# A transformer layer on one core: mask added to landed bias pairs by GpSimd, six score stacks, and two activations kept in DRAM

## What was changed

- The mask product on TensorE is gone. GpSimd adds the mask, as a number, to each pair of bias blocks in `prob` once it has landed, and VectorE's score step waits for that.
- `stack` holds six heads in place of four, and SyncE issues its transfers, by a table of slots.
- `xin` has one buffer in place of two. The adapted input with its bias row goes to DRAM (`kept_x`), and comes back into `tok` ahead of the residual sum.
- The value ahead of the last normalisation goes to DRAM (`kept_y`). Its statistics, scale and offset, rotation and store are done in slots 11 to 39 one batch later; the last batch's stay at its end, stored in four parts. Scale and offset by `gamma` and `beta` are two operations of VectorE in place of one of VectorE and two of GpSimd, and the input's adaptation is two operations in place of three.

```diff
 QK_AT = ((45, 47), (7, 9), (16, 18), (30, 32))
-STACK_AT = (9, 10, 9, 9)
+STACK_AT = ((49, 50, 57, 58), (10, 10, 10, 11), (20, 21, 25, 26), (34, 35, 41, 42))
...
-LOAD_X_AT, STATS_AT, ADAPT_AT, EXPERT_AT = 8, 18, 26, 20
-X_TURN_AT = (36, 38, 40, 42)
+LOAD_X_AT, LOAD_Y_AT, EXPERT_AT = 1, 11, 20
+STATS_AT, ADAPT_AT, X_TURN_AT = (12, 14, 16, 20), (22, 24, 26, 28), (36, 38, 40, 42)
+Y_STATS_AT, AFFINE_AT, ROTATE_AT, STORE_AT = (15, 21, 23, 25), (27, 29, 34, 35), (30, 32, 36, 38), 39
...
-BO_AT, B2_AT, UP_B_AT = (43, 44, 50, 51), (13, 15, 17, 19), (45, 46, 47, 48)
-ROTATE_AT = (57, 59, 61, 62)
+BO_AT, B2_AT, UP_B_AT = (43, 44, 51, 52), (13, 15, 17, 19), (45, 46, 47, 48)
+KEEP_X_AT, X_BACK_AT, KEEP_Y_AT = 53, 50, 57
 MASK_AT = (49, 53, 57, 61)
...
-        mask_eye = sb("mask_eye", [P, P], BF16)
         sel_T = sb("sel_T", [A, A])
-        xin = [sb(f"xin{u}", [P, TB, D]) for u in range(2)]
+        xin = sb("xin", [P, TB, D])
...
-        stack = sb("stack", [P, HG, 2, S], F32R)
+        stack = sb("stack", [P, STACKS, 2, S], F32R)
...
+        def head_in(gg, j):
+
+            h = HG * gg + j
+            return h % STACKS, 64 * (h // STACKS + 1)
+
...
+                def load_stack(gg, j):
+                    place, _ = head_in(gg, j)
+                    h = HG * gg + j
+                    if h >= STACKS:
+                        sp.wait_ge(score_full, 16 * ((h - STACKS) // HG) + 12 + (h - STACKS) % HG + 1)
+                    sp.wait_ge(qk_hi, 2 * gg + 2)
+                    sp.wait_ge(qk_lo, 2 * gg + 2)
+                    for quad, (q, step) in enumerate(((0, 2), (1, 1), (0, 3), (1, 2))):
+                        sp.dma_start(stack[DH * quad:DH * (quad + 1), place, :, :].bitcast(F32),
+                                     parts[DH * j:DH * (j + 1), q:q + step + 1:step, :].bitcast(F32)).then_inc(stack_in[place], 16)
...
+                        for j in range(HG):
+                            for g in range(1, G) if n < B else ():
+                                if s == STACK_AT[g][j]:
+                                    load_stack(G * n + g, j)
+                            if s == STACK_AT[0][j] and c < B:
+                                load_stack(G * c, j)
...
+                        if s == 0 and n == 0:
+                            sp.wait_ge(xin_biased, TB)
+                            sp.dma_start(rows_of(kept_x, 0), xin[:]).then_inc(x_kept, 16)
                         if s == LOAD_X_AT and c < B:
-                            if a >= 0:
-                                sp.wait_ge(o_read, TB * a + TB)
+                            sp.wait_ge(x_kept, 16 * c)
                             load_x(sp, c)
                             load_ada(c)
 
-                            sp.wait_ge(mask_ready, TB * (n + 1))
+                            sp.wait_ge(mask_ready, TB * c)
                             load_mask(sp, c)
-                        if s == 0 and n >= 2:
+                        if s == LOAD_Y_AT and n >= 2:
+                            sp.wait_ge(z_turned, KB * n)
+                            sp.wait_ge(y_kept, 16 * (n - 1))
+                            sp.dma_start(tok[:], rows_of(kept_y, n - 2)).then_inc(y_in, 16)
+                        if s == STORE_AT and n >= 2:
                             sp.wait_ge(out_ready, 2 * TB * (n - 1))
                             sp.dma_start(rows_of(out, n - 2), tok[:]).then_inc(out_done, 16)
+                        if s == X_BACK_AT and n < B:
+                            if a >= 0:
+                                sp.wait_ge(y_biased, TB * n)
+                            sp.wait_ge(x_kept, 16 * c)
+                            sp.dma_start(tok[:], rows_of(kept_x, n)).then_inc(x_back, 16)
+                        if s == KEEP_X_AT and c < B:
+                            sp.wait_ge(xin_biased, TB * c + TB)
+                            sp.dma_start(rows_of(kept_x, c), xin[:]).then_inc(x_kept, 16)
+                        if s == KEEP_Y_AT and 1 <= n < B:
+                            sp.wait_ge(up_read, TB * n)
+                            sp.dma_start(rows_of(kept_y, a), res[:]).then_inc(y_kept, 16)
                         store_split(t)
                         load_split(t)
-                sp.wait_ge(out_ready, 2 * TB * B)
-                sp.dma_start(rows_of(out, B - 1), tok[:]).then_inc(out_done, 16)
-                sp.wait_ge(out_done, 16 * B)
+                for q in range(TB):
+                    sp.wait_ge(out_ready, 2 * (TB * (B - 1) + q + 1))
+                    sp.dma_start(out[B - 1, q * P:(q + 1) * P, :], tok[:, q, :]).then_inc(out_done, 16)
+                sp.wait_ge(out_done, 16 * (B + TB - 1))
...
+                def sines(b, q):
+                    pool.wait_ge(affine, TB * b + q + 1)
+                    if TB * b + q >= 2:
+                        pool.wait_ge(out_ready, 2 * (TB * b + q - 1))
+                    quads, crossed = (t.rearrange("p (n c) -> p n c", c=4) for t in (tok[:, q, :], raw[q % 2][:]))
+                    for h in range(2):
+                        sine = scal[:, b, 4 + 2 * h:5 + 2 * h]
+                        pool.tensor_scalar(crossed[:, :, 2 * h], quads[:, :, 2 * h + 1], sine, None, ALU.mult).then_inc(sined, 1)
+                        pool.tensor_scalar(crossed[:, :, 2 * h + 1], quads[:, :, 2 * h], sine, -1.0, ALU.mult, ALU.mult).then_inc(sined, 1)
 
...
+                def bias_mask(pair):
+
+                    m = 2 * pair
+                    q = m % 16 // HG
+                    pool.wait_ge(bias_in[pair % PAIRS], 16 * (pair // PAIRS + 1))
+                    if m // 16 % G == 0 and m % HG == 0:
+                        pool.wait_ge(mask_ready, TB * (m // SLOTS) + q + 1)
+                    held = prob[:, m % PROBS:m % PROBS + 2, :]
+                    pool.tensor_tensor(held, held, mask_add[:, q:q + 1, :].to_broadcast([P, 2, S]), ALU.add).then_inc(biased, 1)
+
                 for q in range(TB):
...
+                        if s % 2 and 3 <= t and t + 5 < BLOCKS:
+                            bias_mask((t + 5) // 2)
...
-                                    pool.wait_ge(normed, TB * a + q + 1)
-                                    pool.tensor_tensor(tok[:, q, :], tok[:, q, :], row["gamma"][:], ALU.mult).then_inc(gained, 1)
-                                    pool.wait_ge(gained, TB * a + q + 1)
-                                    add_row(tok[:, q, :], tok[:, q, :], "beta", affine)
-                                    pool.wait_ge(affine, TB * a + q + 1)
-                                    quads, crossed = (t[:, q, :].rearrange("p (n c) -> p n c", c=4) for t in (tok, res))
-                                    for h in range(2):
-                                        sine = scal[:, a, 4 + 2 * h:5 + 2 * h]
-                                        pool.tensor_scalar(crossed[:, :, 2 * h], quads[:, :, 2 * h + 1], sine, None, ALU.mult).then_inc(sined, 1)
-                                        pool.tensor_scalar(crossed[:, :, 2 * h + 1], quads[:, :, 2 * h], sine, -1.0, ALU.mult, ALU.mult).then_inc(sined, 1)
+                                    sines(a, q)
                         if c < B:
...
-                def load_stack(gg, j):
-
-                    if gg:
-                        act.wait_ge(score_full, 16 * (gg - 1) + 12 + j + 1)
-                    act.wait_ge(qk_hi, 2 * gg + 2)
-                    act.wait_ge(qk_lo, 2 * gg + 2)
-                    for quad, (q, step) in enumerate(((0, 2), (1, 1), (0, 3), (1, 2))):
-                        act.dma_start(stack[DH * quad:DH * (quad + 1), j, :, :].bitcast(F32),
-                                     parts[DH * j:DH * (j + 1), q:q + step + 1:step, :].bitcast(F32)).then_inc(stack_in[j], 16)
...
-                        gg = t // 16 + 1
-                        if n < B and gg < G * B and 0 <= s % 16 - STACK_AT[gg % G] < HG:
-                            load_stack(gg, s % 16 - STACK_AT[gg % G])
...
+                    place, landed = head_in(gg, j)
                     if q == 0:
-                        te.wait_ge(stack_in[j], 64 * (gg + 1))
-                    if m % SLOTS % 4 == 0 and gg % G == 0:
-                        te.wait_ge(mask_ready, TB * (m // SLOTS) + q + 1)
-                    te.matmul(score[:], stack[:, j, 0, q * P:(q + 1) * P], stack[:, j, 1, :], start=True, stop=False)
-                    te.matmul(score[:], mask_eye[:], mask_add[:, q, :], start=False, stop=True).then_inc(score_full, 1)
+                        te.wait_ge(stack_in[place], landed)
...
+                def affine_norm(dst, src, q, kind, gain, offset):
+
+                    link(v.scalar_tensor_tensor(dst[:, q, :], src[:, q, :], agg[kind][:, q, 0:1], gain[:], ALU.subtract, ALU.mult))
+                    return v.scalar_tensor_tensor(dst[:, q, :], dst[:, q, :], rstd[kind][:, q, :], offset[:], ALU.mult, ALU.add)
...
-                    link(normalise(x, x, q))
-                    link(v.tensor_tensor(x[:, q, :], x[:, q, :], scale_row[:], ALU.mult))
```

(107 more changed lines are left out.)

57 lines of the change are left out of this document (29 added, 28 removed).

## The computation

```python
# per batch: S = 512 tokens, D = 512, 16 heads of 32, FF = 2048
x = relu(f + dt * df(f, A_grid, B_grid))
xa = ln(x) * (1 + scale) + shift                 # scale, shift from the time step
scores = q(xa) @ k(xa).T / sqrt(32) + bias       # bias [16 heads, 512, 512] of each batch
scores = where(mask, -inf, scores)
x = xa + (softmax(scores) @ v(xa)) @ Wo + bo
x = x + gelu2((ln(x) * g2 + beta2) @ W1 + b1) @ W2 + b2
h = gelu(x @ down_W.T + down_b)
h = h @ expert_W[domain].T + expert_b[domain] + emb[domain]
y = ln(h @ up_W.T + up_b + x) * gamma + beta
out = rotate_pairs(y, theta, phi)
```

## Where the time went without the edit

| what | value |
|---|---|
| time, median of 3 | 4931.61 us (4925.1 to 4934.63) |
| the profiled execution's own time | 4909.39 us |
| its span | 4907.6 us |
| granted TensorE clock, mean | 0.934 |
| TensorE busy | 4241.5 us (86%) |
| VectorE busy | 2707.0 us (55%) |
| ScalarE busy | 2027.9 us (41%) |
| GpSimd busy | 914.3 us (19%) |
| DMA | 914.07 MB, mean 186 GB/s |
| chain that ended last, by engine | TensorE 61%, DMA 10%, VectorE 6%, GpSimd 5%, ScalarE 4%, ScalarE's issues 3% |
| chain, stack transfers | 9% of the span, 6.5 us median from issue to landing |

### Profiler output for the unedited kernel

The page is one execution under the profiler, slowest core; times in us unless marked ns, Lnnn a source line. Parts: engine busy times, 40 slices in busy tenths (PEclk is TensorE's granted clock), DMA queues, the critical chain, the costliest instruction groups (busy, mean ns, idle before and its releaser), DMA issues.

```text
span 4907.6 us, 71478 instructions
## 1 busy us (share of the span) xinstructions
PE 4241.5 (86%) x25720; PEld 3084.0 (63%) x25720; DVE 2707.0 (55%) x5272; ACT 2027.9 (41%) x4312; POOL 914.3 (19%) x909
## 2 busy tenths in 40 slices
PE   6993789798988979798988989898989989897977
PEld 3442557575766757575766757575767667575755
DVE  8993445554555555555555555555555555555454
ACT  0002555444444444444444544444444444444431
POOL 0002023303021121303030121203030211213032
PEclk9996999898999989898989989898989999898988
DMA  3225768565656666565756667565767566665633
GB/s 119 104 96 155 209 211 262 173 214 172 215 167 215 198 198 213 172 217 159 239 172 201 190 203 215 176 205 166 232 177 216 166 216 199 199 214 161 212 120 102
DMA packets 399002, 914.07 MB, mean 186 GB/s; under 512 B 46000, under 2 KB 67296, under 8 KB 398656
## 3 DMA queue, kind: packets, MB, share of 16 engines
q1 hardware_dynamic: 315968, 757.39, 47.7%
q10 hardware_dynamic: 82176, 151.06, 12.3%
q0 software_dynamic: 512, 1.05, 0.1%
HBM read 715.94 MB, written 58.79 MB: 158 GB/s over the span
## 4 chain that ended last, share of the span: by engine, by line
PE 61%; DMA 10%; DVE 6%; POOL 5%; ACT 4%; ACTq 3%; issue 3%; SPq 0%; DVEq 0%; POOLq 0%
PE bank L874 41%; DMA stack<-parts 9%; PE bank L944 6%; PE bank L935 4%; PE bank L965 4%; PE bank L936 3%; ACTq L776 3%; ACT probT L741 2%; PE bank L897 1%; POOL res L703 1%; POOL tok L654 1%; PE bank L951 1%; POOL tok L696 1%; DVE prob L1115 1%; DVE stats L542 1%
## 5 line engine op out<-in xcount | busy, mean ns | idle before, releaser
L741 ACT ACTIVATE probT<-bank 128x512 f32<-128x512 f32 x1024 | 607.7, 593 | 1536.7 <-PE bank L944 1532.5
L1115 DVE CUSTOM_DVE_ANT_0 prob<-bank,prob 128x512 f32<-128x512 f32 x1024 | 704.6, 688 | 920.3 <-PE bank L936 904.5
L733 ACT ACTIVATE prob<-prob,low 128x512 f32<-128x512 f32 x1024 | 733.7, 717 | 444.1 <-issue 225.0
L874 PE MATMUL bank<-zT,w 128*128 128x512 f32 x3072 | 798.5, 409 | 22.8 <-issue 19.6
L874 PE MATMUL bank<-w,gparts 128*128 128x512 f32 x3072 | 791.9, 407 | 11.7 <-DVE gparts L1172 11.1
L944 PE MATMUL bank<-ident,prob 128*128 128x128 f32 x4096 | 656.8, 285 | 137.5 <-ACT probT L741 125.1
L935 PE MATMUL bank<-stack 128*128 128x512 f32 x1024 | 521.4, 509 | 280.6 <-DMA stack<-parts 146.4
L944 PEld LDWEIGHTS bank<-ident,prob 128*128 128x128 f32 x4096 | 526.0, 147 | 326.2 <-ACT prob L733 128.1
L874 PEld LDWEIGHTS bank<-zT,w 128*128 128x128 f32 x3072 | 576.2, 190 | 165.2 <-issue 40.6
L874 PEld LDWEIGHTS bank<-w,gparts 128*128 128x128 f32 x3072 | 578.3, 191 | 136.7 <-issue 20.0
L651 POOL TENSOR_TENSOR rstd<-var,minus_half 128x1 f32<-128x1 f32 x192 | 123.3, 646 | 1811.8 <-DVE var L546 1811.7
(11 more groups left out here) (175 smaller groups left out, 5208.1 us busy)
## 6 DMA issues: line engine op xcount, KB each, us to landing
w<-split_w SPq DMA_DIRECT2D x720, 512.0 KB, 4.4
prob<-in_fside_Bx16xSxS SPq DMA_DIRECT2D x512, 512.0 KB, 3.8
stack<-parts ACTq DMA_DIRECT2D x1024, 128.0 KB, 6.5
split_w<-w SPq DMA_DIRECT2D x48, 512.0 KB, 3.6
field<-in_x SPq DMA_DIRECT2D x16, 1024.0 KB, 5.4
x<-total ACTq DMA_DIRECT2D x16, 1024.0 KB, 5.9
xin<-x SPq DMA_DIRECT2D x16, 1024.0 KB, 9.3
out<-tok SPq DMA_DIRECT2D x16, 1024.0 KB, 6.3
```

Source lines behind the costliest of these rows:

```text
L733: act.activation(prob[:, m % PROBS, :], prob[:, m % PROBS, :], ACT.Exp, bias=low[:, i:i + 1], scale=-1.0, accum_out=total[:, gg % 2, i:i + ...
L741: act.activation(probT[:, m % TURNED, :], turned[:], ACT.Copy).then_inc(turn_copied, 1)
L874: mm = te.matmul(dst, stat(hs, k), mov(hm, k), start=start and n == 0, stop=stop and n == count - 1)
L1115: v.tensor_tensor_reduce(prob[:, m % PROBS, :], score[:], prob[:, m % PROBS, :], -1.0, MIN_START, ALU.add, ALU.min, low[:, i:i + 1]).then_ ...
```

## On the chip

Run time went down by 7.9%.

The changed kernel takes 4540.88 us (median of 4 runs, 4526.28 to 4552.94) against 4931.97 us: a ratio of 0.9208, 95% interval 0.9178 to 0.9237.

What follows compares the result with a forecast made beforehand. TensorE was taken to bound the feed-forward stretch and to wait for others around the batch's border. Gains of 150, 120, 95, 60 and 10 us made 435, less 45: 390 us gained, 4540 us, range 4400 to 4690.

Steps and rivals of the forecast that it cites:

- The mask swap: Feed-forward slots: dropping TensorE's mask product, some 0.22 us in 43 of a batch's 64 blocks, gains 150 us.
- all other counter-effects: GpSimd's mask additions, SyncE's sixteen stack transfers perhaps delaying bias loads, 64 MB more DRAM traffic: 45 us taken off.
- it should keep up: GpSimd's mask addition to 512 pairs: 2.9 us a pair fits in two slots of about 7 us.
- Stacks: TensorE's 146.4 us wait for stack transfers: six stacks let two heads of each group land slots earlier, 120 us back.
- ScalarE freed of issuing them: TensorE's 125.1 us wait for copies of turned blocks: SyncE issues the stack transfers in ScalarE's place, 60 us back.
- the 3% of the chain: Share of the chain of waits that the prediction gave to ScalarE issuing stack transfers, partly delaying copies of turned blocks.
- The deferred end: TensorE's 133.8 us wait for VectorE's score step: moving the end-of-batch chain into feed-forward slots gives 95 us back.
- the last batch's end: End of the last batch: it loses GpSimd's two row operations, some 10 us gained.
- The slower outcome: GpSimd's additions at 6.5 us a pair pace each batch at 268 us, near 5150 us in all; slower 0.09.

## Looking back

### Why the time came out as predicted, and which steps did not

The time, 4540.88 us, is almost the 4540 us predicted. That closeness is luck: two kinds of term were wrong by about as much in opposite directions. The cost of GpSimd's additions was put too small, and so was the gain by the stacks.

The main cause of the gain is the handling of the score stacks, 312 of the 391 us. With only the issue of the stack transfers moved from ScalarE to SyncE, the kernel before takes 4776.61 us, 152 us less than before. With six stacks and their earlier slots as well it takes 4616.22 us, 160 us less again. With the deferred end of a batch, its copies in DRAM and the fewer row operations it takes 4529.11 us, 87 us less again (81 us by the ratios to the kernel before). Six stacks and their slots were not tried apart, nor the parts of the deferred end. Moving the mask to GpSimd completes the change, and gives 4540.88 us: no gain.

**The mask swap: the step that failed.** The prediction gave 150 us for the TensorE products and kept GpSimd's cost, with all other counter-effects, within 45 us, because at 2.9 us for a pair in two slots of about 7 us "it should keep up". The first size was near: with the mask left out, the changed kernel takes 4404.26 us, and with the product back on TensorE 4529.11 us, so the product costs 125 us (120 us by ratios). GpSimd keeps up too, at 2.2 us for a pair and 41% busy. Its addition still costs 118 to 137 us (by ratios and by medians), which takes back all of it; on the kernel before, the swap alone makes it 44 us longer (4966.81 against 4922.41 us). The rate of an engine says nothing of two things that the traces show:

- VectorE's steps with two SBUF inputs wait beside the additions. The step that makes the low part of the activated feed-forward took 750 ns before, 1200 ns with the additions, and 779 ns with the product back on TensorE; a step that reads a PSUM bank stayed at 750 ns, and the score step, in which VectorE adds the bias to the scores and which reads a bank and one SBUF tile, went from 688 to 686 ns. VectorE's busy time was 2929.8 us with the additions and 2666.7 us with no mask. The Trainium skill, in the page SBUF — State Buffer, section Who interferes with whom, states that a VectorE instruction with two SBUF inputs contends with a GpSimd instruction that reads SBUF, and that one with a single SBUF input outside the two-port modes does not. This trace agrees: one such step took 2.63 us beside an addition of 2.67 us, and of 256 such steps 102 took over 900 ns, and 88 of these ended 0.53 to 0.56 us after an addition.
- The addition is one more link between the landing of a bias pair and the score step. With no mask VectorE waited 86 us for pairs to land; with the additions it waited 142 us for GpSimd behind them.

No run takes the two apart. TensorE's waits show both: with the additions its idle time is 102 us longer than with no mask (580.8 against 478.4 us), 55 us of it behind the score step (166.0 against 110.7 us) and 49 us behind VectorE's steps that make `zT` and `gparts`, operands of the feed-forward products (91.0 against 41.6 us). Its busy time is 43 us longer, with the same 24,696 instructions and a mean granted clock of 0.943 against 0.954.

**Stacks: the right mechanism, sized too small.** The prediction gave 120 us for transfers that land in time and 60 us for ScalarE freed of issuing them; the runs give 160 and 152 us. The waits themselves fell about as forecast: with SyncE issuing, TensorE's wait for ScalarE's copies of turned blocks went from 125.1 to 57.4 us, and with six stacks as well its wait for transfers went from 143.6 to 22.2 us. What was missed is what came with them. ScalarE issued 1,024 transfers of 0.6 us in one list with the exponentials, which lost 225.0 us to it, and the 3% of the chain that the prediction quotes are some 147 us of the span, not 60. Between the profiled spans before and with SyncE issuing (4907.6 and 4780.2 us) lie 127 us; 87 of them are less idle time of TensorE and 40 are shorter busy time of the same instructions.

**The deferred end: near in time beside early stacks, little beside late ones.** It was given 95 us, and 10 us for the last batch's end; it brings 81 to 87 us beside early stacks, of which some 5 us lie behind the last turn of scales (169.6 against 164.8 us). Beside four stacks issued by SyncE it brings only 24 us (4752.97 against 4776.61 us). There the wait that it was aimed at did fall, by 109 us: TensorE's wait for the score step went from 140.0 to 30.6 us, which bears out the cause that the prediction named. But the waits for late stacks (143.6 to 205.7 us) and for turned blocks (57.4 to 96.8 us) grew by 101 us. Beside six stacks the wait for the score step went from 161.8 to 111.7 us, and with the additions to 166.0 us. Part of what holds it now are bias pairs that land late in a burst of transfers at the batch's end. SyncE's queue, and then GpSimd's wait, in the kernel after (start, duration; in brackets the idle time before and what ended it):

```profile
2135.20 0.50 SPq L672 DMA_DIRECT2D kept_y<-res  x1
2135.81 4.63 SPq L592 DMA_DIRECT2D stack<-parts  x4
2140.54 2.16 SPq L620 DMA_DIRECT2D w<-split_w  x4
2142.75 17.41 SPq L518 DMA_DIRECT2D prob<-in_fside_Bx16xSxS  x4
```

```profile
2151.37 2.12 POOL L718 TENSOR_TENSOR prob<-prob,mask_add 128x1024 f32<-128x1024 f32 x1 [10.30 <-DMA prob<-in_fside_Bx16xSxS]
```

A store of 1 MB (`kept_y`), four stack pieces and four weight loads of 512 KB are issued within 8 us ahead of the bias pair. That the burst delays it is read from this trace; a later slot for the store was not tried.

**A term that was missing: the clock.** The changed kernel with the mask product back on TensorE has the same 25,720 TensorE instructions as the kernel before, yet TensorE is busy 4133.8 us in place of 4241.5 us, and the mean granted clock rose from 0.934 to 0.964. In the last quarter of one batch, where TensorE idled most (15.8 us before, 6.9 us then), it rose from 0.80 to 0.96. In the kernels of this case the mean clock was higher where TensorE idled less over the whole span: 0.905 at 872 us (the swap alone on the kernel before), 0.934 at 666 us, 0.954 at 478 us (no mask) and 0.964 at 394 us. Of the 380 us between the spans of these two kernels (4907.6 and 4528.0 us), 108 us are shorter busy time and 272 us less idle time. The waits that the prediction added up, 120, 95 and 60 us, make 275 us, close to the idle time alone; the busy time had no term.

The slower outcome that the prediction named, GpSimd pacing each batch, did not occur: a pair took 2.2 us, not 6.5 us, and GpSimd idled 1220 us until bias pairs landed.

### What to carry to other kernels

Price work moved to an idle engine by what its operands and its place in a chain do to the neighbours, and not by its rate alone: here 125 us saved on TensorE came back as 118 to 137 us, through VectorE's slower steps and a longer way to the score step. DMA issues that stand in the queue of an engine on the path are work of that engine; moving 1,024 of them to a free queue gave 152 us. When a sum comes out right, undo its terms one at a time before believing any of them.

### What the runs showed of the hardware

- Issuing one stack transfer holds the issuing queue for 0.6 us on either engine (median 617 ns on ScalarE, 598 ns on SyncE). On ScalarE this stood between computing instructions.
- Beside a mask addition of GpSimd, a VectorE step of two SBUF inputs and 512 columns took up to 2.63 us; its median is 693 ns with the additions and without, and its longest 1.77 us without. Of 256 such steps 102 took over 900 ns, and 88 of these end 0.53 to 0.56 us after an addition. Eleven steps met an addition and stayed short; ten of them had begun before it.
- In the quarter that ends a batch TensorE's granted clock was 0.80 before, with 15.8 us of idle time, and 0.96 with the deferred end, the six stacks and the product on TensorE, with 6.9 us. It does not follow the idle time of each stretch: in the first quarter of the same batches it went from 0.95 to 0.92, while the idle time fell from 7.8 to 4.8 us.
